# A quantised feed-forward tail: VectorE scales the product of the third item back, instead of the second, behind each new row scale

## The chip, the core and the metric

One core of one Trainium2 chip runs the whole program. The metric is device microseconds of one execution. Three runs of the kernel before took 1591.23, 1591.58 and 1593.21 us, a median of 1591.58 us.

## What is computed

The program takes x (16 sequences of 64 tokens, 512 wide: 1024 rows) and a context of the same shape, and adds four residual parts in turn: cross attention with rotary positions, a ternary feed-forward part, cross attention with RMS-normed queries and keys, and a feed-forward part with int8 fake quantisation. The change lies in the last:

```python
def _fake_quant_lastdim(x):
    s = jnp.maximum(jnp.max(jnp.abs(x), axis=-1, keepdims=True) / 127.0, 1e-08)
    return jnp.clip(jnp.round(x / s), -127.0, 127.0) * s

h = _layernorm(vit_embeds, gamma, beta)
h = _fake_quant_lastdim(h) @ _fake_quant_lastdim(w1).T + b1
h = jax.nn.gelu(h, approximate=False)
h = _fake_quant_lastdim(h) @ _fake_quant_lastdim(w3).T + b3
```

Both weights are 512 x 512. Every row of h needs its largest absolute value before it can be rounded, so a row's scale stands between the two matrix products.

## The kernel before

The 1024 rows are kept in SBUF as eight tiles of 128 rows. The first three parts and most of the second attention are a long stream of matmuls; each engine has its own program, written out by hand, and the engines meet through semaphores. The class QuantFfn holds the last part, and its methods are called by the five engine programs at the end of the second attention, each in an order written by hand. That order alone sets what stands behind what.

The last part has 16 items. Items 0 to 7 are the first linear layer on row tiles 0 to 7, items 8 to 15 the second layer on the same tiles. What an item passes through, with the engine and the line at which it is recorded:

- VectorE, `find_scale`: for items 4 to 7 it first adds beta (L490; for items 0 to 3 GpSimd did that), then the largest absolute value of a row (L494), the scale (L495) and its inverse (L496). For items 8 to 15 it first waits for the gelu of its tile.
- ScalarE, `round`: multiplies by the inverse and rounds (L501).
- TensorE, `turn`: four transposes into one of two PSUM banks (L509).
- ScalarE, `copy`: to bf16 in a ring of four slots (L518).
- TensorE, `multiply`: four matmuls into one of four PSUM banks (L527); it needs the bank of four items earlier to be drained.
- VectorE, `dequant`: scales the product back by the row scale and the weight scales, and so drains the bank (L536).
- Items 0 to 7: GpSimd adds b1 (`bias`, L542), ScalarE takes the gelu (L547). Items 8 to 15: the sum with x (`finish`, L553), on GpSimd, but for items 13 and 15 on VectorE; SyncE then stores the row tile.

The orders of the engines, as far as the prediction needs them:

- VectorE: row scales 0 to 3, dequant 0 and 1, a copy of the weight scales of layer two (L446), and then the loop that the change touches: row scale n, dequant n-2, for n from 4; finish 13 and 15 stand behind their dequants.
- ScalarE: round n, gelu n-4 (for n up to 11), copy n, for n from 4.
- TensorE: multiply n, turn n+2, for n from 2.
- GpSimd: the multiplications by gamma (`weigh`, L472) mixed with bias 0 to 3, then for n from 4 to 7 `base` n-3 (adds b3 to x, L480) and bias n, then base 5 to 7, then finish 8 to 12 and 14.

Of the kernel before, what the change touches and what calls it, by code (L numbers as in the profile page):

```python
# [556 lines left out]
def attention(nc, st, tag, rope, weights, mask=None, tail=None):  # L557
# [45 lines left out]
    for u in range(UNITS):  # L603
        g, n = divmod(u, 4)
# [24 lines left out]
    with ExitStack() as ctx:  # L629
# [311 lines left out]
        def _(eng):  # L941
            chain = Chain(eng, chained)
# [184 lines left out]
            tail.dequant(eng, 0)  # L1127
            tail.dequant(eng, 1)
            tail.copy_weight_row(eng, 1)
            for n in range(4, len(tail.ITEMS) + 2):  # L1130
                if n < len(tail.ITEMS):
                    tail.find_scale(eng, chain, n)
                tail.dequant(eng, n - 2)
                if n - 2 in tail.LATE:
                    tail.finish(eng, n - 2)

        @block.scalar
        def _(eng):
# [547 lines left out]
```

## Time and profile before

| what | value |
|---|---|
| median of three runs | 1591.58 us |
| the profiled execution, whole | 1589.58 us |
| its span (first to last instruction) | 1587.8 us |
| TensorE busy | 1494.7 us, 94% |
| VectorE busy | 957.3 us, 60% |
| ScalarE busy | 588.2 us, 37% |
| GpSimd busy | 569.6 us, 36% |

The shares are means over a program with quite different stages. In the 40 slices of the span TensorE is busy 90% or more nearly throughout; the last slice, of about 40 us, is the one that holds the quantised part, and there TensorE is down to six tenths while VectorE is at seven, its highest. What the change is worth has to be read from that stage. All times below are microseconds from the span's start.

### The profile page before, as it was taken

What the parts mean: (1) busy time and instruction counts of PE and PEld (TensorE: products, weight loads), DVE (VectorE), ACT (ScalarE), POOL (GpSimd) and SP (SyncE); (2) the same over time, 40 slices, a digit from 0 to 9 for tenths busy, and PEclk for the clock granted to TensorE, in tenths of its full rate; (3) what the DMA queues carried; (4) which work ended last, traced back from release to release, by engine and by line L of the source; (5) the groups of instructions that cost most, each with busy time, mean ns of one, the idle gap of its engine ahead of it and who ended that gap; (6) DMA issues with size and microseconds to landing.
All of it is one profiled execution on the core that took longest, in us unless ns stands there. A gap on an engine that the chain in (4) does not pass through costs nothing. (4 is left out here: it accounts for less than half of the span.)

```text
span 1587.8 us, 28705 instructions
## 1 busy us (share of the span) xinstructions
PE 1494.7 (94%) x11536; PEld 1281.4 (81%) x11536; DVE 957.3 (60%) x1954; ACT 588.2 (37%) x1416; POOL 569.6 (36%) x468
## 2 busy tenths in 40 slices
PE   4999999999999978998679999999999999999986
PEld 3788888888888867886569888888999888889973
DVE  6666566665666665664846545565555546555587
ACT  3222132222222215442235444443544444344456
POOL 2544363443535304662223222231222223141248
PEclk8999999999999998999879999999999999999998
DMA  6111020111102002220211101010111101010201
GB/s 177 40 41 41 28 63 25 48 34 34 53 16 67 1 21 60 79 55 0 71 50 34 35 28 41 14 55 2 41 28 28 41 28 41 1 54 16 72 10 53
DMA packets 81229, 64.44 MB, mean 41 GB/s; under 512 B 7280, under 2 KB 66928, under 8 KB 81104
## 3 DMA queue, kind: packets, MB, share of 16 engines
q1 hardware_dynamic: 80240, 62.47, 13.6%
q8 instruction: 91, 1.49, 0.4%
q10 hardware_dynamic: 864, 0.20, 0.1%
q14 instruction: 34, 0.28, 0.1%
HBM read 60.56 MB, written 2.10 MB: 39 GB/s over the span
## 5 line engine op out<-in xcount | busy, mean ns | idle before, releaser
L142 POOL TENSOR_TENSOR att_w_lo<-att_w_raw,att_w_hi 128x512 fp32r<-128x512 f32 x160 | 202.8, 1293 | 174.4 <-ACT att_w_hi L137 174.4
L1294 POOL TENSOR_TENSOR att_probs<-att_probs,att_total 128x512 f32<-128x512 f32 x64 | 82.8, 1294 | 476.7 <-DVE att_total L1033 357.6
L70 PE MATMUL att_proj<-att_w_hi,kv_hi 128*128 128x256 f32 x768 | 223.5, 291 | 8.6 <-PEq L223 8.6
L70 PE MATMUL att_proj<-att_w_lo,kv_hi 128*128 128x256 f32 x768 | 218.7, 285 | 0.0
L70 PE MATMUL att_proj<-att_w_hi,kv_lo 128*128 128x256 f32 x768 | 218.6, 285 | 0.0
L70 PE MATMUL att_proj<-att_w_hi,att_o_hi 128*128 128x512 f32 x512 | 206.0, 402 | 6.0 <-issue 3.9
L70 PE MATMUL att_proj<-kv_hi,att_w_hi 128*128 128x512 f32 x512 | 207.2, 405 | 0.0
L70 PE MATMUL att_proj<-kv_lo,att_w_hi 128*128 128x512 f32 x512 | 201.9, 394 | 0.0
L70 PE MATMUL att_proj<-kv_hi,att_w_lo 128*128 128x512 f32 x512 | 201.4, 393 | 0.0
L70 PE MATMUL att_proj<-att_w_lo,att_o_hi 128*128 128x512 f32 x512 | 200.9, 392 | 0.0
L70 PE MATMUL att_proj<-att_w_hi,att_o_lo 128*128 128x512 f32 x512 | 200.8, 392 | 0.0
L1049 DVE TENSOR_TENSOR x_rows<-att_proj,x_rows 128x512 f32<-128x512 f32 x128 | 88.4, 691 | 182.6 <-PE att_proj L70 182.6
L1189 ACT ACTIVATE att_probs_t<-att_att 128x512 f32<-128x512 f32 x96 | 53.9, 596 | 372.0 <-PE att_att L805 372.0
L70 PEld LDWEIGHTS att_proj<-att_w_hi,kv_hi 128*128 128x128 f32 x768 | 147.7, 192 | 10.8 <-issue 9.4
L70 PEld LDWEIGHTS att_proj<-att_w_hi,kv_lo 128*128 128x128 f32 x768 | 147.8, 192 | 0.0
L70 PEld LDWEIGHTS att_proj<-att_w_lo,kv_hi 128*128 128x128 f32 x768 | 147.6, 192 | 0.0
L1179 ACT ACTIVATE att_probs<-att_sco,att_low,att_q_rms 128x128 f32<-128x128 f32 x256 | 113.2, 462 | 59.2 <-DVE att_low L1013 59.2
L1280 POOL TENSOR_TENSOR att_q_cols<-att_turn_a,att_turn_b 128x512 f32<-128x512 f32 x64 | 89.2, 1394 | 101.8 <-DVE att_turn_b L966 101.8
L70 PEld LDWEIGHTS att_proj<-att_w_hi,att_o_hi 128*128 128x128 f32 x512 | 96.1, 188 | 27.3 <-issue 6.5
L70 PEld LDWEIGHTS att_proj<-kv_lo,att_w_hi 128*128 128x128 f32 x512 | 96.6, 189 | 22.2
L973 DVE COPY att_k_rows<-att_proj 128x256 f32<-128x256 f32 x64 | 27.2, 425 | 143.9 <-ACT att_v_rows L1153 143.9
L70 PEld LDWEIGHTS att_proj<-att_w_lo,att_o_hi 128*128 128x128 f32 x512 | 96.0, 188 | 22.1
(152 smaller groups left out, 2945.1 us busy)
## 6 DMA issues: line engine op xcount, KB each, us to landing
att_w_raw<-in_wq SPq DMA_DIRECT2D x64, 256.0 KB, 2.9
att_w_raw<-in_wo SPq DMA_DIRECT2D x64, 256.0 KB, 2.7
ln_stage<-in_ctx_t SPq DMA_DIRECT2D x8, 512.0 KB, 5.0
att_w_raw<-in_wk SPq DMA_DIRECT2D x16, 256.0 KB, 3.0
att_w_raw<-in_wv SPq DMA_DIRECT2D x16, 256.0 KB, 3.2
ffn_w_raw<-in_gate_t SPq DMA_DIRECT2D x10, 256.0 KB, 2.9
ffn_w_raw<-in_up_t SPq DMA_DIRECT2D x10, 256.0 KB, 3.1
ffn_w_raw<-in_down_t SPq DMA_DIRECT2D x10, 256.0 KB, 3.0
```

Source lines behind the costliest of these rows:

```text
L70: ins = eng.matmul(out, a, b, start=(first and n == 0), stop=(last and n == 3 * len(terms) - 1))
L142: eng.tensor_tensor(self.lo[:, chunk], self.raw[:, n % RAW_SLOTS], raw(self.hi[:, chunk]), ALU.subtract)\
L973: eng.tensor_copy(k_rows[:, 2 * j:2 * j + 2], bank[:, :, 0]).then_inc(proj_drained, 1)
L1049: eng.tensor_tensor(st.x[:, row], proj[job % 4][:], st.x[:, row], ALU.add).then_inc(proj_drained, 1)
L1179: ins = eng.activation(probs[:, u % 2, b], sco[(u * SJ + i) % 2][:, c * KL:(c + 1) * KL], ACT.Exp, bias=low[:, u % 2, one], scale=q_rms[:, ...
L1189: eng.activation(probs_t[:, slot], att_bank("turn", u, i)[:], ACT.Copy).then_inc(turned_copied, 1)
L1280: eng.tensor_tensor(dst, a, b, ALU.add).then_inc(rotated, 1)
L1294: eng.tensor_tensor(probs[:, u % 2, 0:n], probs[:, u % 2, 0:n], total[:, u % 2, 0:n].unsqueeze(2).broadcast_to([P, n, KL]), ALU.mult)\
```

## The change

One row scale, that of item 4, is taken out of VectorE's loop and put ahead of it; inside the loop the row scale of item n is followed by the scaling back of item n-3 instead of n-2. No instruction is added or dropped, and the other engines' programs are unchanged.

```diff
             tail.copy_weight_row(eng, 1)
-            for n in range(4, len(tail.ITEMS) + 2):
+            tail.find_scale(eng, chain, 4)
+            for n in range(5, len(tail.ITEMS) + 3):
                 if n < len(tail.ITEMS):
                     tail.find_scale(eng, chain, n)
-                tail.dequant(eng, n - 2)
-                if n - 2 in tail.LATE:
-                    tail.finish(eng, n - 2)
+                tail.dequant(eng, n - 3)
+                if n - 3 in tail.LATE:
+                    tail.finish(eng, n - 3)
```

On VectorE, at the head of the loop, as a piece of the difference. The first two rows are the end of row scale 4 (the inverse is the last step of a row scale), and the L536 row is the dequant of item 2, which reads product bank 0.

```order
 L495 TENSOR_SCALAR ffn1_scale<-ffn1_top 128x1
 L496 RECIPROCAL ffn1_inv<-ffn1_scale 128x1
+L490 TENSOR_TENSOR ffn1_y<-ffn1_y,ffn1_beta 128x512
+L494 TENSOR_REDUCE ffn1_top<-ffn1_y 128x1
+L495 TENSOR_SCALAR ffn1_scale<-ffn1_top 128x1
+L496 RECIPROCAL ffn1_inv<-ffn1_scale 128x1
 L536 SCALAR_TENSOR_TENSOR ffn1_y<-att1_proj0,ffn1_scale,ffn1_w_row 128x512
```

The four instructions of row scale 5 now stand ahead of dequant 2, and so every later row scale stands ahead of the dequant that it stood behind.

On VectorE, at the end of the loop. The first row is the end of row scale 15, the first L536 row the dequant of item 13 before and of item 12 after, L553 the finish of item 13, and the last row the dequants of items 14 and 15.

```order
 L496 RECIPROCAL ffn_inv<-ffn_scale 128x1
-L536 SCALAR_TENSOR_TENSOR ffn_y<-att_proj,ffn_scale,ffn_w_row 128x512
+L536 SCALAR_TENSOR_TENSOR ffn_y<-att_proj,ffn_scale,ffn_w_row 128x512 x2
 L553 TENSOR_TENSOR x_rows<-x_rows,ffn_y 128x512
 L536 SCALAR_TENSOR_TENSOR ffn_y<-att_proj,ffn_scale,ffn_w_row 128x512 x2
```

Behind the last row scale VectorE now has four dequants and a finish ahead of the last finish, where it had three and one.

## Rows read from the trace of the kernel before

**Rows 1.** Groups of instructions by line, 1549 to 1588 us: busy, mean ns, idle before.
```profile
L536 DVE SCALAR_TENSOR_TENSOR ffn_y<-att_proj,ffn_scale,ffn_w_row 128x512 f32<-128x512 f32 x16 | 11.9, 750 | 6.0 <-PE att_proj L527 5.9
```

**Rows 2.** Chain that ended last, its last lap: start us, us, what.
```profile
1578.48 0.75 DVE ffn_y L536
1579.23 0.60 DVE ffn_top L494
...
1579.85 0.17 DVE ffn_scale L495
...
1580.04 0.17 DVE ffn_inv L496
...
1580.24 0.73 ACT ffn_y L501
...
1581.02 0.66 PE att_sco L509 x4
1581.67 1.74 PE att_proj L527 x8
...
1583.44 0.76 DVE ffn_y L536
...
1584.22 1.00 DVE x_rows L553
```

**Rows 3.** Timeline of ScalarE: start us, us, instruction, idle before and releaser.
```profile
1556.17 0.58 ACT L518 ACTIVATE ffn_x_t<-att_sco 128x512 bf16<-128x512 f32 x1
1557.73 0.72 ACT L501 ACTIVATE ffn_y<-ffn_y,ffn_inv 128x512 f32<-128x512 f32 x1 [0.98 <-DVE ffn_inv L496]
...
1563.85 0.72 ACT L501 ACTIVATE ffn_y<-ffn_y,ffn_inv 128x512 f32<-128x512 f32 x1 [1.22 <-DVE ffn_inv L496]
...
1565.82 0.71 ACT L501 ACTIVATE ffn_y<-ffn_y,ffn_inv 128x512 f32<-128x512 f32 x1
...
1567.28 0.60 ACT L518 ACTIVATE ffn_x_t<-att_sco 128x512 bf16<-128x512 f32 x1 [0.23 <-PE att_sco L509]
...
1572.67 0.61 ACT L547 ACTIVATE ffn_y<-ffn_y 128x512 f32<-128x512 f32 x1
1573.52 0.60 ACT L518 ACTIVATE ffn_x_t<-att_sco 128x512 bf16<-128x512 f32 x1 [0.23 <-PE att_sco L509]
1574.01 0.72 ACT L501 ACTIVATE ffn_y<-ffn_y,ffn_inv 128x512 f32<-128x512 f32 x1
```

**Rows 4.** Timeline of VectorE, items 4 to 6.
```profile
1553.40 0.17 DVE L496 RECIPROCAL ffn_inv<-ffn_scale 128x1 f32<-128x1 f32 x1
1554.62 0.75 DVE L536 SCALAR_TENSOR_TENSOR ffn_y<-att_proj,ffn_scale,ffn_w_row 128x512 f32<-128x512 f32 x1 [1.05 <-PE att_proj L527]
1555.28 1.30 DVE L490 TENSOR_TENSOR ffn_y<-ffn_y,ffn_beta 128x512 f32<-128x512 f32 x1
...
1558.28 0.68 DVE L490 TENSOR_TENSOR ffn_y<-ffn_y,ffn_beta 128x512 f32<-128x512 f32 x1
...
1559.90 0.16 DVE L496 RECIPROCAL ffn_inv<-ffn_scale 128x1 f32<-128x1 f32 x1
```

**Rows 5.** Timeline of GpSimd, from bias 3 on.
```profile
1558.44 1.64 POOL L542 TENSOR_TENSOR ffn_y<-ffn_y,ffn_b 128x512 f32<-128x512 f32 x1 [0.73 <-DVE ffn_y L536]
...
1569.95 1.26 POOL L542 TENSOR_TENSOR ffn_y<-ffn_y,ffn_b 128x512 f32<-128x512 f32 x1
1571.18 3.73 POOL L480 TENSOR_TENSOR x_rows<-x_rows,ffn_b 128x512 f32<-128x512 f32 x3
1574.87 6.17 POOL L553 TENSOR_TENSOR x_rows<-x_rows,ffn_y 128x512 f32<-128x512 f32 x5
1583.40 1.27 POOL L553 TENSOR_TENSOR x_rows<-x_rows,ffn_y 128x512 f32<-128x512 f32 x1 [2.36 <-DVE ffn_y L536]
```

**Rows 6.** Windows: stretch, its length, busy of each engine, granted clock, DMA, GB/s.
```profile
1558.00:1561.00 3.00, 2.50 (x8) 1.39 (x9) 1.96 (x5) 2.32 (x5) 2.56 (x2) 0.54 0.00 0
...
1565.00:1570.00 5.00, 3.94 (x23) 1.97 (x21) 3.72 (x11) 4.25 (x9) 5.00 (x6) 1.00 0.00 0
```

## The prediction

> **What bounds the kernel now.** I read the page first: its 40 slices say that the last 40 us are a stage of their own, so everything below is read there. Then the groups by line of that stretch: the scaling back on VectorE (L536) is busy 11.9 us, and VectorE stands idle 6.0 us ahead of it, 5.9 of that until TensorE has finished the product [rows 1]. Then the chain that ended last, which shows what those waits are part of. One lap of it [rows 2]: dequant 0.75 us, largest value 0.60, scale 0.17, inverse 0.17, round on ScalarE 0.73, transposes 0.66, one product 0.87 (the row has two, 1.74), back to the next dequant but one; with seven gaps of 0.02 to 0.05, some 0.2 together, that is 4.1 us for two items, 2.05 an item. The lap closes because a row scale stands behind a dequant that waits for a product, and that product stands on TensorE behind the transposes of the item ahead. Last the timelines of ScalarE, VectorE and GpSimd, to see what comes next when the lap is opened.
>
> **What the change does to it, part by part.** I name the events by item: inverse n, round n, copy n, bias n. Nothing is added or removed; the dequant moves one row scale back. So its cost is no duration but the new order of waits, and I follow it with the durations of the rows, in four steps.
>
> Step 1, VectorE, items 4 to 7. Up to inverse 4, which ends at 1553.40 + 0.17 = 1553.57, nothing differs. Before, dequant 2 then waits 1.05 us for its product, and the beta addition of item 5 begins at 1555.28 [rows 4]. Now the addition can begin at 1553.57. From an undisturbed addition to the end of its inverse takes 1559.90 + 0.16 - 1558.28 = 1.78 us; where a GpSimd instruction was running the addition took 1.30 instead of 0.68 [rows 4], so 2.4. Inverse 5 comes at 1555.4 to 1556.0. Dequant 2 follows (its product was there at 1554.62, [rows 4]), then row scale 6, whose addition I take as disturbed since GpSimd has work queued, then dequant 3: 1555.4 + 0.75 + 2.4 + 0.75 = 1559.3, less about 0.1 at each of three joints where an independent instruction starts ahead of the end of the last (the slow addition of item 5 began at 1555.28, while dequant 2 ran until 1554.62 + 0.75 = 1555.37 [rows 4]), so dequant 3 ends near 1558.9 to 1559.0. Its bounds are 1558.4 (no addition disturbed) and 1559.7 (each disturbed in full). Before, bias 3, which it releases, began at 1558.44 [rows 5]: dequant 3 becomes later by about 0.4, the only piece of work that the change puts back early on.
>
> Behind the row the Trainium skill has a rule for the slow additions: in "SBUF — State Buffer", section "Who interferes with whom", a VectorE instruction with two SBUF inputs and a GpSimd instruction that reads SBUF shut each other out, and whichever was issued first keeps the port for its whole length. It speaks against this change, for the additions of items 5 and 6 move into a stretch where GpSimd is never idle; the trace agrees as far as 0.68 against 1.30 and as GpSimd's 1.64 beside an addition against 1.26 without [rows 4, 5]. By the rule taken at its worst, the bound of 1559.7 would hold, and the forecast below would lose 0.8 us.
>
> Step 2, ScalarE. Round 5 waited for inverse 5 until 1557.73 and round 7 for inverse 7 until 1563.85, 0.98 and 1.22 us of idle time [rows 3]. Round 5 can now follow copy 4: 1556.17 + 0.49 (copy 11 at 1573.52, round 12 at 1574.01) = 1556.66, with inverse 5 ready 0.7 us or more before. From then on ScalarE and TensorE have a lap of their own, since ScalarE takes round n, gelu n-4 and copy n strictly in this order: round 8 at 1565.82, copy 8 at 1567.28, so 1.46, and 0.49 to the next round: 1.95 us an item [rows 3]. VectorE needs less: 1580.24 - 1578.48 = 1.76 for one dequant and one row scale of layer two [rows 2]. So in layer two the lap of 2.05 can shrink only to 1.95; the head start is worth more. Two laps put round 7 at 1556.66 + 3.9 = 1560.6, against 1563.85. TensorE's clock can eat some of it: between 1558 and 1561 the granted clock was 0.54 (for the most part the lower of its two levels, 1.2 GHz), after TensorE had stood waiting for round 5 to end at 1558.45; at 1565 to 1570, with work in every lap, it was 1.00, 2.4 GHz [rows 3, 6]. At half clock the transposes (0.66) and the product ahead of them (0.87) at most double, 0.66 on two laps and some of 0.87 on one, so round 7 comes by 1562.2 at the latest.
>
> Step 3, GpSimd, which takes the lead from there. Bias 3 starts at 1558.9 and takes 1.64 as before, since row scale 7's addition runs beside it: it ends near 1560.5. Behind it stand base 1, bias 4, base 2, bias 5, base 3, bias 6, base 4 and bias 7, eight instructions at 3.73/3 = 1.24 us [rows 5] with no idle time (dequant 4, behind inverse 7 at about 1560.6, ends at 1561.3, before bias 4's turn at 1561.8). Bias 7 ends at 1560.5 + 9.9 = 1570.45; before it ended at 1569.95 + 1.26 = 1571.21 [rows 5], so it comes only 0.75 earlier, and it had 1.46 to spare until gelu 7 at 1572.67 [rows 3]. This spare is what the change can use up, no more. ScalarE alone would bring gelu 7 at 1560.6 + 4 x 1.95 + 0.6 = 1569.0 (with the low clock 1570.6), so gelu 7 waits for bias 7: 1570.5. Copy 11 follows after the gelu's 0.61, round 12 0.49 later: 1571.6, against 1574.01, so 2.4 earlier. Three laps of 1.95 put round 15 at 1577.45 against 1580.24 [rows 2]: 2.8 earlier.
>
> Step 4, the end. From round 15 to dequant 15 took 1583.44 - 1580.24 = 3.20 [rows 2]: now 1580.65. VectorE must by then be through dequants 12, 13, finish 13 and dequant 14; each waits for its own product, which comes one lap after the other, so the pile is gone in time if inverse 15 is early, which it is now: VectorE's 1.76 against the lap's 1.95. GpSimd from bias 7 on has three bases and five finishes, 3.73 + 6.17 = 9.9 without a pause [rows 5], until 1580.35; finish 13 on VectorE now falls into them, and as an addition beside GpSimd it costs the latter some 0.4 (1.64 against 1.26). Finish 14 then runs from 1580.75 to 1582.0. The last finish, on VectorE, took 1.00 behind it before: finish 14 ended at 1583.40 + 1.27 = 1584.67 and the last finish at 1584.22 + 1.00 = 1585.22, 0.55 later [rows 2, 5]. Now that is 1582.6: 2.6 us earlier. The store behind it does not change.
>
> The sum: span 1587.8 - 2.6 = 1585.2, the profiled execution 1589.58 - 2.6 = 1587.0. That execution lies 2.0 us under the median of the runs, so for the median I say 1591.58 - 2.6 = 1589.0 us, 0.16% less. What a measurement of this kernel can tell from no change is about 0.2%, 3.2 us; the forecast stays inside. From step 1's bounds (bias 3 between 0.5 earlier and 0.8 later) it has a range of its own of 1588.5 to 1589.8.
>
> **The rivals.**
>
> Gelu does not wait for GpSimd. If the biases come sooner than I have them, ScalarE's own lap is all: round 15 at 1560.6 + 8 x 1.95 = 1576.2, 4.0 earlier, and 1587.6 us. For it: GpSimd was idle 0.73 ahead of bias 3 [rows 5]. Against: the eight instructions behind it leave no gap to gain from, so bias 3 would have to start over 1 us sooner than dequant 3 allows.
>
> The head start is lost. If the additions and the low clock take all of the gain in items 5 to 7, layer two alone is left: from round 7 at 1563.85 to round 15 at 1580.24 were 16.39 us, eight laps of 1.95 are 15.6, so 0.8 less, 1590.8 us. For it: 1.30 against 0.68, and the clock of 0.54. Against: round 7 has 1.6 us left even at half clock.
>
> Slower, by VectorE's pile at the end: dequants 12, 13 and 14 at 0.67 and finish 13, which can wait for one GpSimd instruction (1.24) before its 0.69, are 3.9 us behind inverse 15, where 3.20 are free until product 15 is there. It decides from the point where inverse 15 comes less than 0.7 us ahead of round 15; with nothing gained before, the end is 0.7 later, 1592.3 us. For it: VectorE has the highest share of its stage. Against: 1.76 is less than 1.95 over eight items.
>
> Slower, by the clock: if the granted clock fell to 0.54 in layer two as it was in rows 6, a lap would grow by up to the transposes' 0.66, to 2.6, so from round 7 at 1561.5 eight laps end at 1582.3, 2.1 later than before, and the last transposes and two products cost up to 2.4 more: 1596.1 us. Against: the granted clock was 1.00 from 1565 on, and TensorE's gaps get no longer. The Trainium skill says in "TensorE: Matmul & The Clock Gate", Part 1, that low is the default and activity lifts it; by that it stays up here, as the 1.00 agrees.
>
> That the change does not do what it says is excluded by the order of the program.
>
> **How the numbers follow.** Forecast 0.60; gelu not bound by GpSimd 0.13; head start lost 0.15; pile 0.07; clock 0.05. The medians of the kernel's runs scatter by about 1 us, so of the forecast's 0.60 I count 0.12 beyond 3.2 us, and of the first rival's 0.13 all: faster 0.25. Slower by over 0.2% is left to the clock: 0.05. Within 0.2%: 0.70. The range reaches to the first rival and the lost head start: 1587.4 to 1591.2.
>
> **What the new profile would show.** Step 1: the addition of item 5 at about 1553.6 with no wait for TensorE before it, and bias 3 at about 1558.9. Step 2: rounds 5 to 8 behind their copies, without idle time until VectorE. Step 3: GpSimd without a pause from bias 3 to finish 12, ScalarE idle ahead of gelus 5 to 7 until L542, and laps of 2.5 instead of 1.95 there. Step 4: no idle time of VectorE until TensorE but for the last dequants, and finish 13 slower than 0.69. Wrong is the forecast if gelus do not wait, if rounds 13 to 15 still wait for an inverse, or if the stretch from inverse 4 to the last finish shrinks by less than 1.6 or more than 3.2 us.

## The result, and the profile after

The changed kernel took a median of 1589.02 us over 21 runs (1586.62 to 1591.70); beside it the kernel before took 1591.35 us over 21 runs (1588.44 to 1593.58). The ratio is 0.9987, with a 95% interval of 0.9981 to 0.9993: 2.1 us less, 1.1 to 3.0, a gain that is there but lies inside the 0.2%. The forecast was 1589.0 us, 2.6 us under the kernel before.

The span of the profiled execution seems to say the opposite, 1588.2 us against 1587.8. So I first looked for where the two executions part. They do so long before the changed lines. Two stretches of each, at the end of the first attention, where both programs are the same; the columns are as in [rows 6]. First the kernel before, then the changed one:

```profile
570.00:590.00 20.00, 14.08 (x85) 11.27 (x84) 9.73 (x16) 2.77 (x5) 1.04 (x1) 1.00 0.00 1
590.00:610.00 20.00, 11.75 (x44) 8.72 (x45) 12.42 (x36) 9.03 (x16) 4.95 (x4) 0.66 0.27 79
```

```profile
570.00:590.00 20.00, 15.15 (x74) 12.01 (x72) 6.71 (x12) 2.77 (x5) 1.04 (x1) 0.83 0.00 0
590.00:610.00 20.00, 10.89 (x45) 7.87 (x44) 14.85 (x40) 7.60 (x13) 3.92 (x3) 0.70 0.19 54
```

In the second execution TensorE was granted 0.83 instead of 1.00 there and got through 74 matmuls instead of 85. From then on everything is about 2.3 us later, up to inverse 4, which begins at 1555.72 instead of 1553.40 [rows 4]. This has nothing to do with the change, so I count from the start of inverse 4, the last instruction on VectorE up to which both programs are the same. From there to the end of the last finish it was 1585.22 - 1553.40 = 31.82 us before [rows 2, 4]. It is 1585.67 - 1555.72 = 29.95 now: 1.87 us less.

In the groups by line, over the same 37 us behind this shift (1551 to 1588), the row that answers [rows 1]:

```profile
L536 DVE SCALAR_TENSOR_TENSOR ffn_y<-att_proj,ffn_scale,ffn_w_row 128x512 f32<-128x512 f32 x16 | 11.8, 748 | 3.0 <-PE att_proj L527 2.9
```

VectorE still waits for products, but 2.9 us instead of 5.9. Its timeline at items 4 to 6, beside [rows 4]:

```profile
1555.72 0.16 DVE L496 RECIPROCAL ffn_inv<-ffn_scale 128x1 f32<-128x1 f32 x1
1555.81 0.67 DVE L490 TENSOR_TENSOR ffn_y<-ffn_y,ffn_beta 128x512 f32<-128x512 f32 x1
...
1558.17 1.22 DVE L490 TENSOR_TENSOR ffn_y<-ffn_y,ffn_beta 128x512 f32<-128x512 f32 x1
...
1560.33 0.16 DVE L496 RECIPROCAL ffn_inv<-ffn_scale 128x1 f32<-128x1 f32 x1
```

The addition of item 5 stands right behind inverse 4, with no product in between; that of item 6 is the disturbed one. ScalarE, beside [rows 3]: rounds 5 and 7, gelus 5, 6 and 7, rounds 12 and 15.

```profile
1558.97 0.71 ACT L501 ACTIVATE ffn_y<-ffn_y,ffn_inv 128x512 f32<-128x512 f32 x1
...
1562.90 0.72 ACT L501 ACTIVATE ffn_y<-ffn_y,ffn_inv 128x512 f32<-128x512 f32 x1
...
1567.85 0.63 ACT L547 ACTIVATE ffn_y<-ffn_y 128x512 f32<-128x512 f32 x1 [0.32 <-POOL ffn_y L542]
...
1570.32 0.63 ACT L547 ACTIVATE ffn_y<-ffn_y 128x512 f32<-128x512 f32 x1 [0.74 <-POOL ffn_y L542]
...
1572.77 0.63 ACT L547 ACTIVATE ffn_y<-ffn_y 128x512 f32<-128x512 f32 x1 [0.73 <-POOL ffn_y L542]
...
1573.79 0.71 ACT L501 ACTIVATE ffn_y<-ffn_y,ffn_inv 128x512 f32<-128x512 f32 x1
...
1579.64 0.71 ACT L501 ACTIVATE ffn_y<-ffn_y,ffn_inv 128x512 f32<-128x512 f32 x1
```

No round waits for an inverse any more (the 0.98 and 1.22 of [rows 3] are gone). Besides the transposes ahead of its copies, what ScalarE waits for now is GpSimd, at the last three gelus. GpSimd, beside [rows 5]: bias 3, bias 7, three bases, five finishes, finish 14.

```profile
1561.24 1.65 POOL L542 TENSOR_TENSOR ffn_y<-ffn_y,ffn_b 128x512 f32<-128x512 f32 x1 [0.71 <-DVE ffn_y L536]
...
1571.46 1.27 POOL L542 TENSOR_TENSOR ffn_y<-ffn_y,ffn_b 128x512 f32<-128x512 f32 x1
1572.69 3.74 POOL L480 TENSOR_TENSOR x_rows<-x_rows,ffn_b 128x512 f32<-128x512 f32 x3
1576.37 6.20 POOL L553 TENSOR_TENSOR x_rows<-x_rows,ffn_y 128x512 f32<-128x512 f32 x5
1583.86 1.26 POOL L553 TENSOR_TENSOR x_rows<-x_rows,ffn_y 128x512 f32<-128x512 f32 x1 [1.29 <-DVE ffn_y L536]
```

It works from bias 3 at 1561.24 to finish 12 at 1582.57 without a pause. The chain of waits says the same in its own way: where [rows 2] goes from VectorE to ScalarE to TensorE and back, it now runs along GpSimd's queue until gelu 7.

```profile
1569.01 1.17 POOL ffn_y L542
1570.18 0.06 issue
1570.24 1.27 POOL x_rows L480
1571.51 1.24 POOL ffn_y L542
1572.75 0.02 issue
1572.77 0.02 ACT ffn_y L547
```

And VectorE's end: dequant 13, finish 13, dequants 14 and 15, the last finish.

```profile
1580.02 0.75 DVE L536 SCALAR_TENSOR_TENSOR ffn_y<-att_proj,ffn_scale,ffn_w_row 128x512 f32<-128x512 f32 x1 [1.20 <-PE att_proj L527]
1580.80 2.32 DVE L553 TENSOR_TENSOR x_rows<-x_rows,ffn_y 128x512 f32<-128x512 f32 x1
1583.04 1.39 DVE L536 SCALAR_TENSOR_TENSOR ffn_y<-att_proj,ffn_scale,ffn_w_row 128x512 f32<-128x512 f32 x2
1584.47 1.20 DVE L553 TENSOR_TENSOR x_rows<-x_rows,ffn_y 128x512 f32<-128x512 f32 x1
```

Finish 13 took 2.32 us. In the kernel before, where no GpSimd instruction ran beside it, it took 0.69:

```profile
1581.22 0.69 DVE L553 TENSOR_TENSOR x_rows<-x_rows,ffn_y 128x512 f32<-128x512 f32 x1
```

Now it came 0.75 us into GpSimd's finish 11, and it got through only 0.55 us behind the end of finish 12 (1582.57), at 1583.12. Finishes 11 and 12 of GpSimd, the last two of the row of five above:

```profile
1580.05 1.29 POOL L553 TENSOR_TENSOR x_rows<-x_rows,ffn_y 128x512 f32<-128x512 f32 x1
1581.28 1.28 POOL L553 TENSOR_TENSOR x_rows<-x_rows,ffn_y 128x512 f32<-128x512 f32 x1
```

The dequants 14 and 15 behind finish 13 are late by it. All together, from the start of inverse 4 (us):

| event | before | forecast | after |
|---|---|---|---|
| round 5 begins | 4.33 | 3.26 | 3.25 |
| bias 3 begins | 5.04 | 5.5 | 5.52 |
| round 7 begins | 10.45 | 7.2 | 7.18 |
| bias 7 ends | 17.81 | 17.05 | 17.01 |
| gelu 7 begins | 19.27 | 17.1 | 17.05 |
| round 12 begins | 20.61 | 18.2 | 18.07 |
| round 15 begins | 26.84 | 24.05 | 23.92 |
| finish 13 takes | 0.69 | over 0.69, no figure | 2.32 |
| the last finish ends | 31.82 | 29.2 | 29.95 |

### The profile page after: what moved, and what is told of

Its sections match the earlier page's. It is cut to its first block and busy times, and to the rows that moved or that the text cites. A ratio compares the mean times of both kernels' runs of the same rounds, so it can differ in the third digit from the quotient of the medians.

```text
span 1588.2 us, 28705 instructions
## 1 busy us (share of the span) xinstructions
PE 1495.6 (94%) x11536; PEld 1281.9 (81%) x11536; DVE 957.8 (60%) x1954; ACT 587.4 (37%) x1416; POOL 569.8 (36%) x468
```

## The experiments

The theory after the result: the head start of items 5 to 7 makes the gain, GpSimd's queue caps it, and finish 13 beside GpSimd gives 0.8 to 1 us back. Most runs below change the changed kernel at one place; layer one alone and layer two alone start from the kernel before. Most have one profiled execution, and I compare the stretch from inverse 4: rounds 5 to 12 of the first three of these kernels agree with the changed one to 0.02 us in it, while whole runs scatter by 5 us.

**Finish 13 behind the dequants.**

```diff
                 tail.dequant(eng, n - 3)
-                if n - 3 in tail.LATE:
-                    tail.finish(eng, n - 3)
+            for n in tail.LATE:
+                tail.finish(eng, n)
```

> The changed kernel with finish 13 moved behind dequants 14 and 15 on VectorE. All times from the start of inverse 4; the stretch from there to the end of the last finish was 31.82 us before and 29.95 in the changed kernel, where finish 13 took 2.32 us and dequant 15 ended at 28.71. Theory (finish 13 is shut out by two GpSimd instructions and holds dequants 14 and 15 up): dequant 15 ends at 28.1, 0.6 sooner; the stretch 29.4 to 29.7, since both finishes now stand at the end beside GpSimd's finish 14. Rival (dequants 14 and 15 are late because of their own pile or their products): dequant 15 still ends at 28.7, and the stretch grows to 30.3 or more.

VectorE's end, inverse 4 at 1557.49:

```profile
1583.72 1.62 DVE L536 SCALAR_TENSOR_TENSOR ffn_y<-att_proj,ffn_scale,ffn_w_row 128x512 f32<-128x512 f32 x2 [1.20 <-PE att_proj L527]
1585.25 1.71 DVE L553 TENSOR_TENSOR x_rows<-x_rows,ffn_y 128x512 f32<-128x512 f32 x2
```

Dequant 14 now waits for its product and nothing else; dequant 15 ends at 1585.34 - 1557.49 = 27.85, 0.86 sooner than in the changed kernel. The stretch is 29.47. The rival's dequants at 28.7 did not come.

**Finish 13 left out.** GpSimd does not do it either, and the store of that tile does not wait for it.

```diff
-    LATE = (13, 15)
+    LATE = (15,)
...
-                if n not in tail.LATE:
+                if n not in tail.LATE and n != 13:
                     tail.finish(eng, n)
```

> The changed kernel with finish 13 left out: row tile 5 is stored without the sum of the last layer. Times from the start of inverse 4. Theory (finish 13 beside GpSimd is what the end lost): dequant 15 ends at 28.1 and the stretch is 29.0 to 29.1, 0.9 less than the changed kernel's 29.95. Rival (GpSimd's queue alone sets the end): the stretch stays within 0.2 of 29.95.

Inverse 4 at 1553.43:

```profile
1579.67 1.61 DVE L536 SCALAR_TENSOR_TENSOR ffn_y<-att_proj,ffn_scale,ffn_w_row 128x512 f32<-128x512 f32 x2 [1.20 <-PE att_proj L527]
1581.32 1.00 DVE L553 TENSOR_TENSOR x_rows<-x_rows,ffn_y 128x512 f32<-128x512 f32 x1
```

Dequant 15 ends at 27.85 again, and the stretch is 28.89: finish 13, where it stands, costs 1.06 us. GpSimd's queue alone does not set the end.

**Finish 13 on GpSimd.** Only `LATE = (15,)`.

> The changed kernel with finish 13 on GpSimd, between its finishes 12 and 14. Times from the start of inverse 4. Theory (VectorE is freed, but GpSimd's queue, without a pause since bias 3, grows by 1.24): dequant 15 ends at 28.1, finish 14 starts 1.2 later than GpSimd's finish 12 would let it, and the stretch is 29.9 to 30.2, no better than 29.95. Rival (GpSimd has room at the end): 29.0 to 29.2.

VectorE's last finish, and GpSimd's seven; inverse 4 at 1552.90:

```profile
1580.81 1.95 DVE L553 TENSOR_TENSOR x_rows<-x_rows,ffn_y 128x512 f32<-128x512 f32 x1
```

```profile
1573.57 8.64 POOL L553 TENSOR_TENSOR x_rows<-x_rows,ffn_y 128x512 f32<-128x512 f32 x7
```

The stretch is 29.86. VectorE is free in time (dequant 15 ends at 27.87), but the last finish now waits until GpSimd is through at 1582.21: moving finish 13 there gains 0.09, so there is no room on GpSimd either.

**All biases first.**

```diff
             for n in range(4, NT):
-                tail.base(eng, n - 3)
                 tail.bias(eng, n)
-            for t in range(5, NT):
+            for t in range(1, NT):
                 tail.base(eng, t)
```

> The changed kernel with GpSimd's bases 1 to 4 put behind bias 7. Times from the start of inverse 4; round 15 began at 23.92 in the changed kernel and at 26.84 before. Theory (gelus 5 to 7 wait for GpSimd, and GpSimd's queue sets the end): the gelus no longer wait, all laps are 1.95, round 15 begins at 22.7 to 23.0; but GpSimd now idles between the biases, its finishes come later, and the stretch is 30.6 to 31.3, longer than 29.95. Rival (ScalarE's laps set the end, GpSimd follows): the stretch is 28.9 to 29.1. Second rival (gelus do not wait for GpSimd): round 15 stays at 23.9.

ScalarE's round 15, then GpSimd's finishes; inverse 4 at 1554.71:

```profile
1577.52 0.71 ACT L501 ACTIVATE ffn_y<-ffn_y,ffn_inv 128x512 f32<-128x512 f32 x1
```

```profile
1577.37 8.30 POOL L553 TENSOR_TENSOR x_rows<-x_rows,ffn_y 128x512 f32<-128x512 f32 x6
```

No gelu waits, and round 15 begins at 22.81, 1.11 sooner; so gelus 5 to 7 did wait for GpSimd. Yet the stretch is 30.96, longer by 1.01: GpSimd's finishes begin at 22.66 instead of 20.65, because its idle moments between the biases are no longer filled. Rounds that come sooner do not help when GpSimd's sum comes later.

**Layer one alone, layer two alone.** In the first, dequants 2 to 5 stand as in the change, and 5 and 6 together behind row scale 8; from there on the order is that of before. In the second the order of before stands up to row scale 7, nothing is scaled back behind row scale 8, and then comes the order of the change.

The first, against the kernel before, in part:

```diff
-            for n in range(4, len(tail.ITEMS) + 2):
+            tail.find_scale(eng, chain, 4)
+            for n in range(5, len(tail.ITEMS) + 2):
...
-                tail.dequant(eng, n - 2)
+                if n <= 8:
+                    tail.dequant(eng, n - 3)
+                if n >= 8:
+                    tail.dequant(eng, n - 2)
```

> The changed order for layer one alone: dequants 2 to 5 stand a row scale later, then dequants 5 and 6 stand together behind row scale 8, and layer two has the order of before. Times from the start of inverse 4. Theory (the gain is the head start in items 5 to 7, then held back by GpSimd): round 12 begins at 18.1 as in the changed kernel, round 15 at 24.0 to 24.3, and the stretch is 29.4 to 30.0, the whole gain or more. Rival (the gain is the shorter lap of layer two): 31.0 or more.

> The changed order for layer two alone: up to row scale 7 the order of before, from row scale 9 on the dequant of three items back. Times from the start of inverse 4. Theory (the head start is the gain; layer two can only shrink its laps from 2.05 to 1.95): round 7 begins at 10.4 as before, round 15 at 26.1, 0.7 sooner than before, and the stretch is 31.0 to 31.6. Rival (the layer-two lap is the gain): 29.9 to 30.2.

Layer one alone, VectorE's last finish; inverse 4 at 1557.05:

```profile
1585.78 1.20 DVE L553 TENSOR_TENSOR x_rows<-x_rows,ffn_y 128x512 f32<-128x512 f32 x1
```

Layer two alone, inverse 4 at 1552.92:

```profile
1582.99 1.00 DVE L553 TENSOR_TENSOR x_rows<-x_rows,ffn_y 128x512 f32<-128x512 f32 x1
```

Layer one alone gives 29.93, the whole gain, though its round 15 begins at 24.10 and not at 23.92; the median of ten runs was 1589.61 us, a ratio to before of 0.9989 (0.9979 to 1.0000). Layer two alone gives 31.07, 0.75 of the 1.87; its ratio, 0.9997 (0.9987 to 1.0008), cannot be told from no change, so the 0.75 rests on the trace. The gain is the head start, and what the shorter laps of layer two would add is what GpSimd and finish 13 do not let through.

**One more item of lead.** Two row scales ahead of the loop, and the dequant of item n-4 in it.

> The dequant of four items back behind each row scale, two row scales put ahead of the loop. Times from the start of inverse 4. Theory (the lap is already opened at three; what is left is GpSimd's queue): bias 3 starts some 0.6 later, and with it everything on GpSimd, and the stretch is 30.0 to 30.7, no better than 29.95. Rival (more lead, more gain, as from two to three): 29.2 or less.

Gelus 4 to 7 on ScalarE:

```profile
1564.81 0.63 ACT L547 ACTIVATE ffn_y<-ffn_y 128x512 f32<-128x512 f32 x1 [0.62 <-POOL ffn_y L542]
...
1567.28 0.63 ACT L547 ACTIVATE ffn_y<-ffn_y 128x512 f32<-128x512 f32 x1 [0.74 <-POOL ffn_y L542]
...
1569.73 0.63 ACT L547 ACTIVATE ffn_y<-ffn_y 128x512 f32<-128x512 f32 x1 [0.73 <-POOL ffn_y L542]
...
1572.19 0.63 ACT L547 ACTIVATE ffn_y<-ffn_y 128x512 f32<-128x512 f32 x1 [0.73 <-POOL ffn_y L542]
```

The stretch is 30.72, 0.77 worse. Dequants still later mean biases still later (bias 3 begins at 6.67 instead of 5.52, bias 7 ends at 17.79 instead of 17.01), and now four gelus wait for them instead of three. Of the leads of two, three and four items, three is the best here.

**A balanced version.** Three more edits to the changed kernel:

```diff
-    LATE = (13, 15)
+    LATE = (13, 14, 15)
...
-                if n - 3 in tail.LATE:
-                    tail.finish(eng, n - 3)
+            for n in tail.LATE:
+                tail.finish(eng, n)
...
-            for n in range(4, NT):
-                tail.base(eng, n - 3)
-                tail.bias(eng, n)
-            for t in range(5, NT):
+            tail.base(eng, 1)
+            tail.bias(eng, 4)
+            tail.bias(eng, 5)
+            tail.base(eng, 2)
+            tail.bias(eng, 6)
+            tail.bias(eng, 7)
+            for t in range(3, NT):
+                tail.base(eng, t)
```

> The changed kernel with three further edits: GpSimd's order base 1, bias 4, bias 5, base 2, bias 6, bias 7, base 3 to 7; finish 14 on VectorE as well; and VectorE's three finishes all behind dequant 15. Times from the start of inverse 4. Theory (gelus wait for GpSimd, and the end is GpSimd's queue with VectorE's finishes shut out beside it): no gelu waits more than 0.2, VectorE's finishes take 0.69 each, and the stretch is 28.7 to 29.1, about 1 us less than the changed kernel and 2.9 less than before, so 0.18% under the kernel before. Rival (the end is set elsewhere): 29.95 or more.

The three finishes of VectorE, then GpSimd's five; inverse 4 at 1554.59:

```profile
1581.26 1.94 DVE L553 TENSOR_TENSOR x_rows<-x_rows,ffn_y 128x512 f32<-128x512 f32 x3
```

```profile
1575.28 6.16 POOL L553 TENSOR_TENSOR x_rows<-x_rows,ffn_y 128x512 f32<-128x512 f32 x5
```

The stretch is 28.61, 1.34 less than the changed kernel and 3.21 less than before. GpSimd is through at 1581.44, just as VectorE comes to its finishes, and these take 1.94 for three. No gelu waits for GpSimd, and round 15 begins at 22.81. The three edits were made together; what each gives was not measured. The median of 11 runs is 1587.80 us against 1590.86 of the kernel before, a ratio of 0.9982 (0.9972 to 0.9992). By the medians this interval still overlaps that of the changed kernel; it is the stretch in the trace that shows the difference.

**What shut finish 13 out for so long.** Four runs put one more addition of 128x512 on VectorE behind each of the dequants 6 to 12, in a stretch in which GpSimd never pauses.

```diff
+                if 6 <= n - 3 <= 12:
+                    tail.probe(eng, n - 3)
...
+    def probe(self, eng, n):
+        eng.tensor_tensor(self.w_raw[:, 0, 0], self.w_raw[:, 0, 1], self.w_raw[:, 0, 2], ALU.add)
```

> The changed kernel with one more addition on VectorE behind each of the dequants 6 to 12: 128x512, both inputs in SBUF, into the weights of layer one, which are no longer needed. It adds work and asks how long VectorE is shut out by GpSimd, whose queue runs without a pause there. Theory (what decides is when VectorE arrives in GpSimd's running instruction; the runs so far: 0.42, 0.51 and 0.60 us behind its start waited for that one, 0.70, 0.75, 0.90 and 1.07 behind it also for the next): additions that arrive up to 0.6 into an instruction last until 0.5 to 0.7 behind its end, those that arrive at 0.7 or later last 1.2 longer than that; both kinds beside biases and bases as beside finishes. Rival (finishes shut VectorE out for two, the others for one, whenever it arrives): all additions beside biases and bases end 0.5 to 0.7 behind the running instruction, and all beside finishes 1.2 later. Second rival (VectorE always waits until GpSimd's queue has a pause): the first addition, beside base 3 or so, is not through before GpSimd's last finish of that row.

An addition, then the GpSimd finish that it met and the one behind that:

```profile
1575.92 1.34 DVE L540 TENSOR_TENSOR ffn_w_raw<-ffn_w_raw 128x512 f32<-128x512 f32 x1
```

```profile
1575.44 1.27 POOL L556 TENSOR_TENSOR x_rows<-x_rows,ffn_y 128x512 f32<-128x512 f32 x1
1576.67 1.72 POOL L556 TENSOR_TENSOR x_rows<-x_rows,ffn_y 128x512 f32<-128x512 f32 x1
```

Five additions arrived 0.48 us into a GpSimd instruction, beside biases, bases and finishes, and all took 1.34: they got through 0.55 behind the end of the running instruction, and GpSimd's next one was 0.45 longer instead. So it is not that finishes on GpSimd shut VectorE out for two. Since none arrived late, the theory's own case was still open, and the next run let them come later.

> As the run with the seven more additions, but with two small dependent instructions on VectorE (128x1, about 0.2 us each) ahead of each addition, so that it arrives some 0.4 us later. There, the additions arrived 0.48 us into a GpSimd instruction and took 1.34, one GpSimd instruction, beside biases, bases and finishes alike. Theory (a late arrival also waits for the next instruction that is queued): arrivals at about 0.7 or later into an instruction last until 0.5 to 0.7 behind the end of the following one, so 2.0 to 2.4 us in all. Rival (the hand-over is always behind the running instruction, and the 2.32 us of finish 13 had another cause): 0.9 to 1.1 us in all.

```profile
1575.67 0.97 DVE L542 TENSOR_TENSOR ffn_w_raw<-ffn_w_raw 128x512 f32<-128x512 f32 x1
```

```profile
1574.83 1.26 POOL L558 TENSOR_TENSOR x_rows<-x_rows,ffn_y 128x512 f32<-128x512 f32 x1
```

Arrivals at 0.84 took 0.97: again one instruction. For an addition, the theory that a late arrival waits for two has fallen. Two last runs tried the operands and a still later arrival; the first adds in place to a tile of the attention (`eng.tensor_tensor(out, out, self.w_raw[:, 0, 1], ALU.add)`), the second has three small instructions ahead.

> The seven additions with two small instructions ahead of each, as before, but each now in place on a tile of the attention (on the other side of SBUF, no longer needed) with a second input from the weights, as finish 13 adds in place to x with a second input from the other side. Theory A (finish 13 waited for two GpSimd instructions because of where its operands lie): additions that arrive about 0.84 into a GpSimd instruction last until 0.5 to 0.7 behind the next one, some 2.2 us. Theory B (the operands do not matter): 0.97 us, as with both inputs in the weights.

> The seven additions, operands in the weights, with three small instructions ahead of each: they arrive about 1.03 into a GpSimd instruction instead of 0.84. Theory A (there is a point behind which the next queued instruction of GpSimd goes first; for the additions it lies behind 0.85, for finish 13 ahead of its 0.75, since a finish has two waits to go through first): 2.0 us. Theory B (it does not depend on the arrival at all): 0.8 us.

The first of them, then the second:

```profile
1576.17 0.97 DVE L545 TENSOR_TENSOR att_probs<-att_probs,ffn_w_raw 128x512 f32<-128x512 f32 x1
```

```profile
1580.71 0.78 DVE L543 TENSOR_TENSOR ffn_w_raw<-ffn_w_raw 128x512 f32<-128x512 f32 x1
```

0.97 and 0.78: theory B both times. Why a finish on VectorE waited for two stays open. It did so in four kernels, where it came 0.72 to 1.09 us into GpSimd's finish (2.32, 2.32, 2.12 and 1.95 us); with all biases first it came 0.07 and 0.27 into one and waited for that one alone (1.76 and 1.54). In those four, GpSimd's next finish was ready to follow at once, and it kept its usual 1.26 to 1.28 us; where GpSimd had nothing ready to follow, a finish on VectorE that came as late (0.61 to 1.07) ended 0.55 behind the one it met. What is shown is that three things do not make it by themselves: the side of SBUF on which the operands are allocated, a late arrival (tried with additions up to 1.04), and the kind of GpSimd's instruction. A finish differs from my additions in that it waits for the dequant ahead of it and for a base (the late additions wait for a small VectorE instruction only), and in that it works on x and the products, as GpSimd's finishes do on other tiles; neither was tried alone.

## Why the prediction was right, and where it was not

**Step 1** held: the undisturbed addition of item 5, the disturbed one of item 6 (1.22), and bias 3 at 5.52 where 5.5 was said, 0.48 later than before. That item 5's addition would go undisturbed was assumed without a reason, and there was luck in it: GpSimd's queue was full there too, but the addition began 0.1 us before the end of a GpSimd multiplication (1554.18 + 1.73 = 1555.91), so there was next to nothing left to wait for.

**Step 2** held: round 5 at 3.25 for 3.26, round 7 at 7.18 for 7.2, so the clock took nothing. In 1558 to 1561 the granted clock was 1.00 this time, and so it was at the same distance from inverse 4 (1560.3 to 1563.3); TensorE's gap ahead of the transposes of item 5 was 1.35 us and not 2.40.

**Step 3** held, and was the step that mattered: bias 7 and gelu 7 within 0.05 us, round 12 within 0.15. That the gelus really waited for GpSimd is shown by putting the biases first, which moved round 15 by 1.11. I had said laps of 2.5 at items 10 to 12; rounds 9 to 12 begin at 11.10, 13.14, 15.61 and 18.07, so two of these three laps are.

**Step 4** failed in one term. It expected finish 13 to be slower than 0.69 but gave VectorE nothing for that in the sum; it charged GpSimd with 0.4 and let finish 14 follow in GpSimd's queue at 27.35. The 0.4 did not come (finish 12 took 1.28 and ended at 26.85). Finish 13 took 2.32 and held dequants 14 and 15 up, so finish 14 waited for dequant 14 until 28.13, and the last finish came at 29.95 instead of 29.2. The third rival had the right place, VectorE's pile behind the last row scale, and even the reason, a finish that waits beside GpSimd, though for one instruction; I set it aside because VectorE's laps are shorter than those of ScalarE and TensorE. They are, and inverse 15 was there 1.81 us ahead of round 15, but the pile does not form at the row scales: it forms at finish 13, behind them. The gain was 1.87 and not 2.6.

The rule of the Trainium skill ("SBUF — State Buffer", "Who interferes with whom"), that whichever of the two engines issued first keeps the shared port for its whole instruction, agrees with the trace for the additions: each that met GpSimd ended about 0.55 us behind the end of the instruction it met. For a finish beside a row of GpSimd finishes the measured wait was longer than the running instruction, and there the measurement decides.

**The total** met the forecast better than its terms did, and that is luck: 1589.02 for 1589.0. With the trace's 1.87, the longer series of the kernel before (1591.35, 0.2 faster than the three runs) would give 1589.48; the medians lie 2.33 apart, and the ratio's 2.1 us has both 1.87 and 2.6 within its interval. None of the prediction's three signs of being wrong came: the gelus waited, rounds 13 to 15 waited for no inverse, and the stretch shrank by 1.87, between 1.6 and 3.2. The slower rivals and the lost head start did not come; the first rival is refuted by the three waits for L542.

## What to carry to other kernels

When a wait in an in-order queue is removed, add up the queues of the engines that were fed by it, one after the other: here the gain was capped by the third engine in line, which looked idle enough at 36% of the span but had no pause for over 20 us. Two moves of the same kind can point in opposite directions once such an engine is full: here earlier biases that left gaps in its queue made the end later, while a queue with its gaps filled and one finish fewer at its end made it sooner. An addition with two SBUF inputs on VectorE had two prices here, its own and the one beside a busy GpSimd, and it was worst placed right ahead of something that others waited for.

## What the runs showed of the hardware

A VectorE addition of 0.68 us took 0.78 to 1.62 beside GpSimd, by when it came: it ended about 0.55 behind the end of the GpSimd instruction that it met, and GpSimd's next one, where it was ready to follow, took 1.71 instead of 1.26. In one arrangement, a finish of VectorE that came 0.72 to 1.09 us into one of several finishes in a row on GpSimd, it was let through only behind the second (1.95 to 2.32 us in four kernels); why is open.

The runs of one kernel scatter by 5 us, and in the two profiles compared the difference lies at one place: at 570 to 590 us the granted clock was 1.00 in one execution and 0.83 in the other, a mean between the two levels of 2.4 and 1.2 GHz, with TensorE busy for 14.1 and 15.2 of the 20 us. Two profiles of other kernels of this study had inverse 4 at 1552.90 and 1557.49, although all code ahead of it is the same. A change of 2 us in a program of 1590 is read from a stretch with a common start, and not from two spans.
